# Moving second-layer products to a third PSUM bank, and shifting routing and activation work between steps, in a fused LSTM, attention, GRU and expert kernel

## The edit

1. Slot A's second-layer products of steps 2 and 3 write pC instead of pV (`down_bank`); each bank has its own wait for the additions that read it. Step 4 stays in pV.
2. Routing, for tiles up to 12: the softmax on VectorE goes from step 4, between the two LSTM halves, to step 0, between the GRU's two halves; the pick of two experts goes from step 0 to step 2. The tanh of the router takes its logits and the negated maximum as bias, so the subtraction on VectorE is gone; the halving of the logits goes into their copy.
3. On ScalarE the load of the table for exp goes from the end of step 2 to step 3, behind the tanh of the GRU's gates; the kernel's setup conversions go there too (from step 18 on); in step 0 the second half's GELUs go ahead of the GRU's candidate tanh.
4. The low parts of the queries are one VectorE operation of 128 x 512 instead of four of 128 x 128.

```diff
 def route_stages(i):
     at = GS * i + (26 if i < NG - 1 else 25)
-    if i > 12:
-        return at, at + 1, at + 2, at + 3, at + 3
-    return at, at + 1, at + 2, at + 6, at + 8
+    return (at, at + 1, at + 2, at + 3, at + 3) if i > 12 else (at, at + 1, at + 6, at + 8, at + 8)
+
+
+def down_bank(k, slot):
+    return "Y" if slot == "B" else "C" if k % TB in (2, 3) and k < LAST else "V"
...
-def downs_before(k, slot):
-    return max([ORDER[d] + 1 for (at, sl), ds in DOWN_AT.items() if sl == slot and at < k for d in ds], default=0)
+def downs_before(k, bank):
+    return max([ORDER[d] + 1 for (at, slot), ds in DOWN_AT.items() if down_bank(at, slot) == bank and at < k for d in ds], default=0)
...
-TO_EXP = [TB + O_S] + [k + 1 for k, half in UPS if half == 0 and (k + 1, 0) not in UPS and k < T]
+TO_EXP = [TB + O_S] + [k + 2 for k, half in UPS if half == 0 and (k + 1, 0) not in UPS and k < T]
...
# TensorE: turn_probs
+                if downs_before(k, "C"):
+                    pe.wait_ge(acc_done, downs_before(k, "C"))
...
# TensorE: route_x
-                if downs_before(k + 1, "A"):
-                    pe.wait_ge(acc_done, downs_before(k + 1, "A"))
+                if downs_before(k + 1, "V"):
+                    pe.wait_ge(acc_done, downs_before(k + 1, "V"))
...
# TensorE: experts_down
-                        if downs_before(k, slot):
-                            pe.wait_ge(acc_done, downs_before(k, slot))
-                        if slot == "A":
+                        bank = down_bank(k, slot)
+                        if downs_before(k, bank):
+                            pe.wait_ge(acc_done, downs_before(k, bank))
+                        if bank == "V":
                             pe.wait_ge(on_done, count(lambda j: unit_at(j, O_V), k))
                             copied(k)
+                        elif bank == "C":
+                            pe.wait_ge(q_lo, count(latents_at, k))
...
# ScalarE, in the loop over steps, behind the tanh gT
+                if k >= LAG:
+                    setup(k)
+                if k in TO_EXP:
+                    A(spare[:, 1:2], still[:, 0:1], ACT.Exp)
                 for m, e, chunks in UPS.get((k - 1, 0), []):
                     activate(m, e, 0, chunks)
+                if k % TB == 0:
+                    for m, e, chunks in UPS.get((k - 1, 1), []):
+                        activate(m, e, 1, chunks)
...
-                for m, e, chunks in UPS.get((k - 1, 1), []):
-                    activate(m, e, 1, chunks)
+                if k % TB:
+                    for m, e, chunks in UPS.get((k - 1, 1), []):
+                        activate(m, e, 1, chunks)
...
-                    act.wait_ge(r_low, n + 1)
-                    A(th[:, n % 2, :], low[:, n % 2, :], ACT.Tanh, scale=0.5).then_inc(r_th, 1)
+                    act.wait_ge(route[n % 2], 10 * (n // 2) + 1)
+                    A(th[:, n % 2, :], lg[:, n % 2, :], ACT.Tanh, bias=lmax[:, n % 2, 0:1]).then_inc(r_th, 1)
...
# VectorE: q_rest
-                for g in range(HG):
-                    V.scalar_tensor_tensor(qh[:, p % 2, :, 1, g, :],
-                                           pC[:, TOK * g:TOK * (g + 1)].rearrange("p (s b) -> p b s", b=B), 1.0 / SP,
-                                           qh[:, p % 2, :, 0, g, :], ALU.mult, ALU.subtract).then_inc(q_lo, 1)
+                V.scalar_tensor_tensor(qh[:, p % 2, :, 1, :, :],
+                                       pC[:, :].rearrange("p (g s b) -> p b g s", g=HG, b=B), 1.0 / SP,
+                                       qh[:, p % 2, :, 0, :, :], ALU.mult, ALU.subtract).then_inc(q_lo, 1)
...
# VectorE: route_first
-                dve.wait_ge(route[h], at + 1)
-                V.tensor_scalar(low[:, h, :], lg[:, h, :], lmax[:, h, 0:1], None, ALU.subtract).then_inc(r_low, 1)
...
# VectorE: between(k), then behind maximum(...) and ahead of the GRU's second half
-                if k in SOFT:
+                if k in SOFT and SOFT[k] > 12:
                     route_soft(SOFT[k])
...
+                if k in SOFT and SOFT[k] <= 12:
+                    route_soft(SOFT[k])
                 if k in PICK:
                     route_pick(PICK[k])
```

More of the change, by code:

```diff
@@ L245, in build @@
         lmax = sb("lmax", [128, 2, 1])
-        low = sb("low", [128, 2, E])
         th = sb("th", [128, 2, E])
@@ L345, in build @@
         r_copy = sem("r_copy")
-        r_low = sem("r_low")
         r_th = sem("r_th")
@@ L374, in seq, with bank_of @@
             return t[:, :].rearrange("p (t b) -> p t b", b=B)[:, TB * p:TB * (p + 1), :].rearrange("p t b -> p b t")
-        def bank_of(slot):
-            return pV if slot == "A" else pY
+        def bank_of(k, slot):
+            return {"Y": pY, "C": pC, "V": pV}[down_bank(k, slot)]
         def keys(p):
@@ L405, in spread_queries @@
                 if u == 0:
-                    sp.wait_ge(q_lo, HG * (p + 1))
+                    sp.wait_ge(q_lo, p + 1)
                 if n == 0:
@@ L531, in lat_q @@
                 before = [ORDER[d] for (j, slot), ds in DOWN_AT.items() if slot == "B" and j < k for d in ds]
-                if downs_before(k, "B"):
-                    pe.wait_ge(acc_done, downs_before(k, "B"))
+                if downs_before(k, "Y"):
+                    pe.wait_ge(acc_done, downs_before(k, "Y"))
                 if G:
@@ L570, in scores, with turn_probs @@
                 last.then_inc(s_mm, 1)
-            def turn_probs(n):
+            def turn_probs(n, k):
                 pe.wait_ge(exp_done, 4 * (n + 1))
-                pe.wait_ge(q_lo, HG * (n // NU + 1))
+                pe.wait_ge(q_lo, n // NU + 1)
                 if n:
                     pe.wait_ge(pt_split, n)
+                if downs_before(k, "C"):
+                    pe.wait_ge(acc_done, downs_before(k, "C"))
                 for j in range(4):
@@ L591, in values @@
                     pe.wait_ge(on_done, n)
-                if downs_before(k, "A"):
-                    pe.wait_ge(acc_done, downs_before(k, "A"))
+                if downs_before(k, "V"):
+                    pe.wait_ge(acc_done, downs_before(k, "V"))
                 copied(k)
@@ L684, in experts_down @@
                     if at == 0:
-                        if downs_before(k, slot):
-                            pe.wait_ge(acc_done, downs_before(k, slot))
-                        if slot == "A":
+                        bank = down_bank(k, slot)
+                        if downs_before(k, bank):
+                            pe.wait_ge(acc_done, downs_before(k, bank))
+                        if bank == "V":
                             pe.wait_ge(on_done, count(lambda j: unit_at(j, O_V), k))
                             copied(k)
+                        elif bank == "C":
+                            pe.wait_ge(q_lo, count(latents_at, k))
                         else:
                             pe.wait_ge(lat_done, count(latents_at, k + 1))
-                    Y = bank_of(slot)[:, D * at:D * (at + 1)]
+                    Y = bank_of(k, slot)[:, D * at:D * (at + 1)]
                     mm(Y, onesP[:, :], b2P[:, D * e:D * (e + 1)], start=(at == 0))
@@ L715, in _ @@
                 if unit_at(k, O_T) is not None:
-                    turn_probs(unit_at(k, O_T))
+                    turn_probs(unit_at(k, O_T), k)
                 if unit_at(k, O_V) is not None:
@@ L899, in _ @@
                     exps(unit_at(k - 1, O_S))
-                setup(k)
+                if k < LAG:
+                    setup(k)
                 if k in TO_GELU:
                     A(spare[:, 0:1], still[:, 0:1], ACT.Gelu)
-                if k in TO_EXP:
-                    A(spare[:, 1:2], still[:, 0:1], ACT.Exp)
                 if latents_at(k) is not None:
@@ L1019, in route_copy @@
                 dve.wait_ge(r_mm, n + 1)
-                V.tensor_copy(lg[:, h, :], pV[:, 256:256 + E]).then_inc(r_copy, 1)
+                V.tensor_scalar(lg[:, h, :], pV[:, 256:256 + E], 0.5, None, ALU.mult).then_inc(r_copy, 1)
                 if slots_used(m, tg):
@@ L1027, in route_first @@
                 dve.wait_ge(r_copy, 2 * n + 1)
-                V.tensor_reduce(lmax[:, h, :], lg[:, h, :], AX.X, ALU.max).then_inc(route[h], 1)
+                V.tensor_reduce(lmax[:, h, :], lg[:, h, :], AX.X, ALU.max, negate=True).then_inc(route[h], 1)
                 li, lj = lg[:, h, :].unsqueeze(2).to_broadcast([128, E, E]), lg[:, h, :].unsqueeze(1).to_broadcast([128, E, E])
@@ L1073, in combine @@
                         dve.wait_ge(acc_done, ORDER[(m, e - 1, tg)] + 1)
-                    V.scalar_tensor_tensor(acc[:, m % 3, tg, :], bank_of(slot)[:, D * at:D * (at + 1)], gates[:, m % 3, tg, e:e + 1],
+                    V.scalar_tensor_tensor(acc[:, m % 3, tg, :], bank_of(k, slot)[:, D * at:D * (at + 1)], gates[:, m % 3, tg, e:e + 1],
                                            acc[:, m % 3, tg, :], ALU.mult, ALU.add).then_inc(acc_done, 1)
```

## What the kernel has to compute

```python
def reference(x, h0, ...):                      # x: 16 x 128 x 128
    # LSTM over the 128 positions, then latent attention (16 heads, causal), residual
    x = x + attn(lstm(x, h0))
    # GRU over the 128 positions; every fourth state passes through a dense layer and tanh
    xt = gru(x, h0)                              # 2048 tokens of 128
    # 8 experts of 128 -> 512 -> 128, two per token
    probs = softmax(xt @ gate_w.T)
    top_w, top_i = top_k(probs, 2)
    top_w = top_w / (top_w.sum(-1) + 1e-09)
    h = gelu(einsum('td,ndh->tnh', xt, w1) + b1)
    out_all = einsum('tnh,nhd->tnd', h, w2) + b2
    return x + (take(out_all, top_i) * top_w).sum(1)
```

## The kernel as it stood

| | before |
|---|---|
| median of three runs | 591.66 us |
| the profiled execution's own time | 585.38 us |
| span of its trace | 583.5 us |
| granted TensorE clock, mean | 0.965 |
| PE busy | 525.2 us (90%), 7376 matmuls |
| DVE busy | 424.3 us (73%) |
| ACT busy | 353.6 us (61%) |
| chain of waits that ended last | PE 70%, DVE 17%, issue 6%, ACT 6% |

### Its profile

How to read it: one execution, slowest core, us unless ns; L and a number is a source line. 1 busy time by engine, 2 the same in 40 slices (tenths; PEclk the granted TensorE clock), 3 DMA queues, 4 the chain that set the end, 5 groups by cost and what they waited for, 6 DMA issues and landing times.

```text
span 583.5 us, 20271 instructions
## 1 busy us (share of the span) xinstructions
PE 525.2 (90%) x7376; PEld 478.7 (82%) x7418; DVE 424.3 (73%) x2402; ACT 353.6 (61%) x1297; POOL 33.8 (6%) x85
## 2 busy tenths in 40 slices
PE   8979787988698999989899999898999998889998
PEld 4746575888588989989898989898989988889998
DVE  4446789778867878788787878787879787764332
ACT  2235446864366676767675767676766767565562
POOL 6000000000000000000000000000000000000000
PEclk9789989799769999999999999999999999999999
DMA  8910101010101001010101010101011010100000
GB/s 203 333 16 5 21 1 21 2 17 11 19 3 14 9 11 17 13 14 4 19 11 20 3 20 14 15 7 15 12 16 12 8 14 14 18 1 2 12 6 10
DMA packets 75118, 14.32 MB, mean 25 GB/s; under 512 B 71411, under 2 KB 74111, under 8 KB 74638
## 3 DMA queue, kind: packets, MB, share of 16 engines
q1 hardware_dynamic: 74566, 11.96, 11.4%
q10 hardware_dynamic: 456, 1.08, 0.6%
HBM read 7.78 MB, written 1.05 MB: 15 GB/s over the span
## 4 chain that ended last, share of the span: by engine, by line
PE 70%; DVE 17%; issue 6%; ACT 6%; SPq 0%; DMA 0%; DVEq 0%; ACTq 0%
PE pH L488 17%; PE pV L488 12%; PE pG L488 11%; PE pY L488 11%; PE pL L488 8%; PE pS L488 5%; PE pC L578 4%; ACT hid L865 2%; PE pC L488 2%; DVE latNlo L977 2%; DVE acc L1074 1%; DVE gB L1138 1%; DVE ghi L1141 1%; DVE glo L1144 1%; ACT gC L880 1%
## 5 line engine op out<-in xcount | busy, mean ns | idle before, releaser
L865 ACT ACTIVATE hid<-pH,b 128x256 f32<-128x256 f32 (+1 forms) x320 | 116.5, 433 | 3.9 <-PE pH L488 3.9
L488 PE MATMUL pH<-ghi,w1hi 128*128 128x256 f16 (+1 forms) x320 | 76.6, 254 | 9.3 <-ACT hid L865 7.4
L488 PE MATMUL pY<-w,hid 128*128 128x128 f32 x608 | 85.0, 283 | 0.0
L488 PE MATMUL pH<-ghi,w1lo 128*128 128x256 f16 (+1 forms) x320 | 77.0, 255 | 0.0
L488 PE MATMUL pH<-glo,w1hi 128*128 128x256 f16 (+1 forms) x320 | 76.9, 255 | 0.0
L488 PEld LDWEIGHTS pY<-w,hid 128*128 128x128 f32 x608 | 74.5, 193 | 0.2
L872 ACT ACTIVATE gT<-pG 128x32 f32<-128x32 f32 x128 | 24.8, 194 | 68.4 <-PE pG L488 68.1
L488 PE MATMUL pV<-w,hid 128*128 128x128 f32 x416 | 58.2, 283 | 0.0
L1125 DVE SCALAR_TENSOR_TENSOR gRZ<-gT,g 128x32 f32<-128x32 f32 x128 | 24.4, 191 | 44.2 <-ACT gT L872 43.8
L880 ACT ACTIVATE gC<-pG 128x16 f32<-128x16 f32 x128 | 23.6, 184 | 51.4 <-PE pG L488 51.0
L1138 DVE TENSOR_TENSOR gB<-gRZ,gC 128x16 f32<-128x16 f32 x128 | 22.5, 176 | 43.7 <-ACT gC L880 41.2
(11 more groups left out here) (177 smaller groups left out, 1572.1 us busy)
## 6 DMA issues: line engine op xcount, KB each, us to landing
w<-in_w SPq DMA_DIRECT2D x2, 2048.0 KB, 12.9
qbd<-qh SPq DMA_DIRECT2D x256, 16.0 KB, 1.9
out<-acc SPq DMA_DIRECT2D x16, 64.0 KB, 1.5
xT<-in_xT ACTq DMA_DIRECT2D x1, 960.0 KB, 8.2
hid<-in_WqT SPq DMA_DIRECT2D x1, 512.0 KB, 5.8
hid<-in_Wout SPq DMA_DIRECT2D x1, 512.0 KB, 10.5
lWh<-in_lWh SPq DMA_DIRECT2D x1, 256.0 KB, 2.9
lWx<-in_lWx SPq DMA_DIRECT2D x1, 256.0 KB, 3.2
```

What stands on the lines that cost most here:

```text
L488: return nc.tensor.matmul(o, lhsT=lhsT, rhs=rhs, start=start, stop=stop, skip_group_check=True)
L865: A(hid[:, e % NHID, c, 0:W], pH[half][:, W * at:W * (at + 1)], ACT.Gelu, bias=b1[:, e, c:c + 1], scale=1.0 / SP).then_inc(gelu, 1)
```

## On the chip

Faster: a run takes 3.1% less time than it did.

The changed kernel takes 572.75 us, the median of four runs (571.55 to 575.16). The kernel before, run beside it, took 591.38 us (four runs, 588.89 to 593.7). The ratio is 0.969 with a 95% interval of 0.964 to 0.974, so the kernel is 3.1% faster. The profiled execution took 572.81 us, its span is 571.0 us and its mean granted clock 0.955; the one of before had 585.38 us, 583.5 us and 0.965.

The account below looks back on a forecast made before the run. TensorE, busy for 90% of the span, was taken to bound the kernel. Gains of 7.8 (steps 2 and 3), 4 (GELUs) and 0.5 us (lighter VectorE) sum to 12.3 us off 591.7 us; predicted 579.5 us, range 571 to 588.

Parts of the forecast that it names:

- three waits that return each period: TensorE's waits in steps 2, 3 and 0, of 10.6, 5.0 and 7.4 us, all go: 23.0 us.
- VectorE's unbroken row up to gRZ: VectorE's work up to gRZ of step 3, which the candidate product needs, takes back half of 15.6 us.
- the 15.6 us in steps 2 and 3: Router's product waiting for the slot A addition, 10.6 us, and slot A waiting for the router's copy, 5.0 us.
- the 1.26 us by which TensorE could come earlier: In steps 2 and 3, TensorE could be 0.88 + 0.38 us earlier without its waits.
- The table load fits ahead of the candidate's tanh, barely: ScalarE, step 3: the 1.28 us load fits ahead of gC, whose idle time was 1.46 us.
- The GELUs of step 0: Earlier GELUs end the first-layer product's 7.4 us wait; 4 us kept, as VectorE's transposed values hold the projection.
- The lighter VectorE in steps 1, 3 and 4: Less VectorE work in these steps brings perhaps 0.5 us in all.
- The pick: In step 2 it adds four VectorE operations and moves the work up to gRZ back by 0.1 to 0.3 us.
- The sum, 12.3 us: Whole-kernel gain: 7.8 us in steps 2 and 3, 4 us for the GELUs, 0.5 us for lighter VectorE.
- the bank's term: Steps 2 and 3: 7.8 us kept of the 15.6 us of waits that pC removes.
- The slower side: GRU's chain over ScalarE and VectorE sets the pace; 0.9 us lost in each of 14 periods, 598 us; chance 0.05.
- the late tanh: Step 0: the candidate's tanh comes some 0.3 us later, a cost per period if the GRU's chain sets the pace.

## Review

### Why the prediction was right, and where its sizes were off

The cause of the gain is the PSUM bank of the second-layer products in steps 2 and 3. With that move alone the kernel took 576.53 us against 588.54 us for the kernel before, 12.0 us, about three quarters of the 15.9 us that the whole change is worth by its periods. A period is eight steps of the pipeline and lasts 31.10 us before and 29.88 us after, where the clock is full; 13 of them hold such products. The second part is the place of the router's softmax: with the routing's places put back in the changed kernel, the period is 0.27 us longer, 3.5 us in 13 periods. The other two moves that were undone alone, the GELUs of step 0 and the table load, are worth nothing that can be measured (572.85 and 571.49 us without them, 572.75 us with both).

In steps 2 and 3 the bank gives 0.87 us a period when it is moved alone and 0.88 us on top of all the rest. In step 5 it takes 0.09 us back in the changed kernel: there the transposes that share the new bank start 0.25 us behind the VectorE operation that they need, and 0.15 us behind it with the second-layer products back in the old bank. Over all eight steps the bank is thus 0.90 of the 1.22 us by which the period shrank when it is moved alone, and 0.77 when it is put back in the changed kernel; the softmax is 0.27. That leaves 0.05 to 0.18 us for what was not undone alone: the subtraction that is gone, the single operation for the queries' low parts and the setup conversions. Their shares are open.

- **TensorE bounds the kernel, and three waits that return each period can go.** Right: it was busy for 90% of the span and then for 93%, and the waits of 10.6, 5.0 and 7.4 us went down to nothing, 0.5 and 1.6 us, which is 20.9 of the 23.0 us forecast. Two costs came up that the sum had at nothing: TensorE's projection in step 1 waits 6.3 us for VectorE's transposed values, up from 0.7, and the shared bank costs the 0.09 us a period in step 5. The Trainium skill's page "Perfetto Trace Analysis", section "Optimizing Tensor Performance", has the rule behind the first two: independent matmul groups should rotate through different PSUM banks, so that the emptying of one overlaps the next. The runs agree: 12.0 us for the one bank.
- **VectorE's unbroken row up to gRZ eats half of the 15.6 us in steps 2 and 3.** gRZ is VectorE's product of the gates with the state, which TensorE needs for the GRU's candidate product. The mechanism was right, the size was off; this is the largest of the mis-sized terms that count. Half, 7.8 us, was booked without a working, where 12.0 us were kept. The trace of before already had the number: in step 3 VectorE's gRZ ended at 344.32 and TensorE's candidate product started at 345.22, without a wait, and one period later the two were at 375.53 and 376.40. These are the two instructions in the kernel before, VectorE's and TensorE's:

```profile
344.13 0.19 DVE L1125 SCALAR_TENSOR_TENSOR gRZ<-gT,g 128x32 f32<-128x32 f32 x1
```

```profile
345.22 0.29 PE L488 MATMUL pG<-gRZ,gW 128*128 128x16 f32 x2
```

With 0.87 to 0.90 us between them, only the rest of the 1.26 us by which TensorE could come earlier, 0.36 to 0.39 us, could be lost. The bank alone kept 0.90 us a period, 12.0 us in all; TensorE's new wait for gRZ is 0.40 us. With 0.70 us of VectorE's work moved behind gRZ this wait was gone, the period fell from 29.88 to 29.71 us and the kernel took 569.72 us, which shows that the row is what ends last there. The other half of those 0.40 us was given back one step later.
- **The table load fits ahead of the candidate's tanh, barely.** Right: it and the call behind it end 0.12 us before that tanh. But its move was not needed. With the load put back at the end of step 2, the gates' tanh of step 3 comes 0.6 us later, VectorE is not ready for it before that, and the kernel is no slower (571.49 us).
- **The GELUs of step 0 bring 4 of 7.4 us.** Wrong: they bring nothing (572.85 us with them put back, 572.75 us with them moved). The prediction had named the reason, the transposed values that hold the projection, and took it for a part of the sum; it is all of it. The wait of 7.4 us turned into one of 6.3 us for those values one step later. With the GELUs put back, steps 0 and 1 together last the same within 0.02 us.
- **The lighter VectorE in steps 1, 3 and 4 brings 0.5 us.** Too small: the softmax stood ahead of the gRZ which the candidate product of step 5 needs, and this product waited 0.25 us for it in nearly every period of the kernel before. In the changed kernel it starts 0.02 us behind the start of the last product of the values, and 0.31 us behind it with the softmax put back. The removal is worth 0.27 us a period, 3.5 us in all. The pick, feared to cost 0.1 to 0.3 us in step 2, cost nothing: steps 2 and 3 last 7.20 us together with the pick there and with the routing put back.
- **The sum, 12.3 us, against 18.6 us between the medians.** That the number came this close is in part luck: the 4 us booked for the GELUs, which are worth nothing, nearly made up for the 4.2 us that the bank's term was short. By the runs the parts are 12.0 + 3.5 us, plus next to nothing for the rest, which makes 15.5 us, and the periods say 15.9 us. The remaining 3 us are not traced to the change. The kernel before varies with its mean granted clock: in later runs it took 588.5 us at 0.956, 584.95 us at 0.965 and 592.43 us at 0.942; the changed kernel took 572.7 us at 0.955 and 571.55 us at 0.964. In the profiled execution of either kernel the clock is below full only in the first 215 us. At like clocks the difference is 13 to 16 us, and the runs of before that the result rests on, at 591.38 us, lie in the upper part of that spread. Their own clocks are not recorded, so this last step is argued and not shown.

The slower side (the recurrent chain over ScalarE and VectorE sets the pace, and the pick, the table load and the late tanh add 0.9 us a period) did not come: the table load and the late tanh of step 0 cost nothing that the runs can show, and VectorE holds TensorE back in two short places each period, by 0.40 us at gRZ of step 3 and by about 0.45 us (6.3 us in 14 times) at the projection of step 1. The 598 us given for this side do not follow from its terms either: 0.9 us in 14 periods is 12.6 us, which cancels the gain of 12.3 and leaves about 592 us, or gives 604 us if there is no gain at all.

### What to carry to other kernels

A wait that returns each period is worth its length only as far as the next engine in order has slack; read the distance from that engine's last instruction to where it is needed, and book it as a number and not as a half. A removed wait is worth nothing if, one step later, the same engine waits for something that the change did not make earlier, so add up the steps up to the next meeting of the engines, as with steps 0 and 1 here. Where a bank is shared by unrelated work, moving one user to a bank that is idle in those steps costs no instruction; the price is one more wait where the old owner comes back (here about 0.1 us a period at the transposes of step 5, though the condition had been met over 4 us before).

### What the runs showed of the hardware

The four low-part operations of 128 x 128 from PSUM took 0.88 us together in the timeline of before, the one operation of 128 x 512 that replaced them 0.68 us in that of the changed kernel. TensorE has no recurring wait for what they write in either kernel.

A table load took 1.28 us in every place of every run, and the next activation started 0.01 to 0.02 us behind it. With the load put back at the end of step 2 it stands right behind another activation (that one ended at 364.25, the load ran from 364.26 to 365.54, the next started at 365.56), and the whole switch cost 1.31 us. The Trainium skill's page "ScalarE: Activation LUTs", section "What ACT_TABLE_LOAD costs", gives about 1283 ns for the load, with which the trace agrees, and another 1380 ns of drain for every switch, which the trace does not show here; the measurement decides.

The clock's dips come early, and they differ between the two profiled executions. These are the stretches from 120 to 215 us of before and of after (stretch, length, busy time and instructions of PE, PEld, DVE, ACT, POOL, then the granted clock, DMA share, GB/s):

```profile
120.00:180.00 60.00, 50.20 (x758) 46.63 (x760) 46.66 (x286) 33.40 (x137) 3.06 (x8) 0.86 0.10 12
180.00:215.00 35.00, 32.51 (x462) 31.16 (x463) 27.28 (x160) 22.30 (x81) 1.36 (x4) 0.95 0.09 11
```

```profile
120.00:180.00 60.00, 52.48 (x739) 48.75 (x737) 44.10 (x270) 31.96 (x132) 2.81 (x8) 0.77 0.10 12
180.00:215.00 35.00, 33.43 (x498) 31.97 (x497) 28.80 (x168) 23.75 (x88) 1.39 (x4) 1.00 0.10 11
```

From 120 to 180 us the changed kernel was granted 0.77 of full speed and the one before 0.86. Both profiled executions reach step k = 58 at the same time (214.9 and 215.0 us), although the changed one has two periods with moved products behind it by then (from k = 34 and k = 50). This fits an early gain that was lost to the clock, which is argued and not shown. Why the dips fall where they do was not tried.
